# First chunk of three tiles, and the second chunk's x requested earlier

## The diff under test

The chunks are now 3, 3, 4, 4, 4, 2, 4, 4, 4 tiles. The first tile's value products stand in the pair of score buffers, the second and third in the two accumulators, and no fourth tile follows; the second group of the second chunk's scores waits for the first tile's rows (x1 at 1). The first two loads of the second chunk's x wait for V's first block, where they waited for the fifth. Counts, buffers and the places of the halo's work are moved to fit.

```diff
-TILES = (4, 3, 4, 4, 3, 2, 4, 4, 4)
+TILES = (3, 3, 4, 4, 4, 2, 4, 4, 4)
...
-HALO_AT = (4, 5, 7, 8, 9, 11, 12, 13)
+HALO_AT = (3, 4, 6, 7, 8, 10, 11, 12)
...
-                return pso[t] if t < 2 else ps_s01 if t == 2 else pso[(t + 1) % 2]
+                return ps_s01 if t == 0 else pso[(t + 1) % 2]
...
-                return xr[q % 2] if q in (2, 3) else xa[q % 2]
+                return xr[0] if q == 2 else xa[q % 2]
...
                 def load_x(c, i):
...
-                    if q >= 4:
-                        e.wait_ge(a["l1"], q - 1)
+                    if q >= 3:
+                        e.wait_ge(a["l1"], 2 if q == 3 else q - 1)
...
                 def load_res(t):
...
-                        e.wait_ge(a["l1"], t + 3)
+                        e.wait_ge(a["l1"], 3)
...
                 load_x(0, 2)
-                load_x(0, 3)
...
-                e.wait_ge(a["vld"][4], 16)
+                e.wait_ge(a["vld"][0], 16)
                 load_x(1, 0)
                 load_x(1, 1)
                 for c in range(NCH):
                     if c + 1 < NCH:
+                        if c == HALO_END:
+                            e.wait_ge(a["hm"], 1)
+                            e.dma_start(out=hacc[0:1, :], in_=xh[0:1, :]).then_inc(a["hx"], 16)
...
                         if c == HALO_END:
-                            e.wait_ge(a["hm"], 1)
-                            e.dma_start(out=hacc[0:1, :], in_=xh[0:1, :]).then_inc(a["hx"], 16)
...
                         if g == 33:
-                            e.wait_ge(a["x1"], 3)
+                            e.wait_ge(a["x1"], 1)
...
                         if t >= 3:
-                            e.wait_ge(a["x1"], t - 2 if t < 5 else t - 1)
+                            e.wait_ge(a["x1"], t - 1)
```

More of the change, by code:

```diff
@@ L185, in x_at @@
             def x_at(q):
-                return xr[q % 2] if q in (2, 3) else xa[q % 2]
+                return xr[0] if q == 2 else xa[q % 2]
             def st_of(q):
-                return st2[q % 2] if q in (2, 3) else st1[q % 2]
+                return st2[0] if q == 2 else st1[q % 2]
             def x_sem(q):
-                return a["xb"][q % 2] if q in (2, 3) else a["xa"][q % 2]
+                return a["xb"][0] if q == 2 else a["xa"][q % 2]
             def x_rows(c, i):
@@ L332, in a_pool @@
                 load_k(0)
-                for i in range(4):
+                for i in range(3):
                     item(0, i)
@@ L391, in a_tensor @@
                     if c == 0:
-                        e.wait_ge(a["tc"], 4)
+                        e.wait_ge(a["tc"], 3)
                     else:
@@ L411, in a_tensor @@
                             for h in range(2):
-                                m = e.matmul(pso[0][0:1, h * 512:(h + 1) * 512], ones,
+                                m = e.matmul(pso[1][0:1, h * 512:(h + 1) * 512], ones,
                                              hacc[:, h * 512:(h + 1) * 512], start=True, stop=True)
@@ L464, in norm @@
                     if c == 1:
-                        e.wait_ge(a["tp"], 4)
+                        e.wait_ge(a["tp"], 3)
                     if c >= 2:
@@ L569, in item @@
                     x = x_at(q)
-                    e.wait_ge(x_sem(q), 16 * (1 if q < 4 else q // 2))
-                    if q >= 4:
-                        e.wait_ge(a["l1"], q - 1)
+                    e.wait_ge(x_sem(q), 16 * (1 if q < 3 else (q + 1) // 2))
+                    if q >= 3:
+                        e.wait_ge(a["l1"], 2 if q == 3 else q - 1)
                     moments(st, x[0:n, 0:512], x[0:n, 512:1024], n)
@@ L618, in halo_stats @@
                     e.wait_ge(a["hm"], 1)
-                    moments(sth, pso[0][0:1, 0:512], pso[0][0:1, 512:1024], 1)
+                    moments(sth, pso[1][0:1, 0:512], pso[1][0:1, 512:1024], 1)
                     e.scalar_tensor_tensor(out=sth[0:1, 14:15], in0=sth[0:1, 34:35], scalar=EPS / S,
@@ L625, in halo_rows @@
                     e.wait_ge(a["hn"], 1)
-                    e.scalar_tensor_tensor(out=hacc[0:1, :], in0=pso[0][0:1, :], scalar=sth[0:1, 15:16],
+                    e.scalar_tensor_tensor(out=hacc[0:1, :], in0=pso[1][0:1, :], scalar=sth[0:1, 15:16],
                                            in1=hacc[0:1, :], op0=ALU.mult, op1=ALU.add
@@ L634, in halo_row_stats @@
                                     scalar2=None, op0=ALU.add).then_inc(a["hv"], 1)
-                for i in range(4):
+                for i in range(3):
                     item(0, i)
-                for i in range(1, 4):
+                for i in range(1, 3):
                     e.wait_ge(a["tp"], i + 1)
```

## The program it belongs to

```python
def attn(x):                       # K: 4096 x 1024, V: 4096 x 1024
    g = gelu(x @ K.T)              # exact gelu
    w = g / norm(g, axis=-1) * sqrt(4096)
    return w @ V
def ffn(x):                        # x_prev: the row before, zero at a sequence's start
    xr = mu_r * x + (1 - mu_r) * x_prev
    xk = mu_k * x + (1 - mu_k) * x_prev
    return sigmoid(xr @ W_r.T) * (square(relu(xk @ W_k.T)) @ W_v.T)
x = x + layernorm(attn(layernorm(x)))
x = x + layernorm(ffn(layernorm(x)))
```

## Baseline

| | before |
|---|---|
| median of 3 runs (lowest) | 1283.81 us (1283.1) |
| profiled execution: own time, span | 1282.02 us, 1281.0 us |
| spans of the cores | 1274.4 to 1281.0 us |
| mean granted clock of the cores | 0.992 to 0.996 |
| TensorE matmul busy | 1236.5 us (97%), 5990 matmuls |
| VectorE, ScalarE, GpSimd busy | 661.6, 549.6, 184.2 us |

### Its profile

The page is one execution under the profiler, slowest core; times in us unless marked ns, Lnnn a source line. Parts: engine busy times, 40 slices in busy tenths (PEclk is TensorE's granted clock), DMA queues, the critical chain, the costliest instruction groups (busy, mean ns, idle before and its releaser), DMA issues.

```text
span 1281.0 us, 18853 instructions; the slowest of 8 cores (1274.4 to 1281.0 us)
## 1 busy us (share of the span) xinstructions
PE 1236.5 (97%) x5990; PEld 587.1 (46%) x5990; DVE 661.6 (52%) x1131; ACT 549.6 (43%) x870; POOL 184.2 (14%) x298
## 2 busy tenths in 40 slices
PE   4998799999999999989999999999999999999997
PEld 2443354444444455474444444444444444444443
DVE  3421664654652674353543452342748677667745
ACT  3631481571274155172741571264144344534442
POOL 5000211211210221111101110101102111211111
PEclk9999899999999999999999999999999999999999
DMA  9997614204212221223222212212995456436341
GB/s 163 161 170 167 215 59 107 83 33 106 84 59 58 83 83 51 82 75 107 75 67 83 82 34 75 83 42 45 181 233 144 120 108 164 135 97 133 99 132 67
DMA packets 99107, 132.70 MB, mean 104 GB/s; under 512 B 68369, under 2 KB 68369, under 8 KB 97218
## 3 DMA queue, kind: packets, MB, share of 16 engines
q1 hardware_dynamic: 92578, 108.17, 30.1%
q0 software_dynamic: 6288, 23.07, 11.3%
q10 hardware_dynamic: 144, 0.26, 0.1%
HBM read 96.55 MB, written 41.98 MB: 108 GB/s over the span
## 4 chain that ended last, share of the span: by engine, by line
PE 84%; another core or an unknown queue 7%; DMA 3%; DVE 3%; issue 1%; ACT 1%; POOL 0%; SPq 0%; DVEq 0%; ACTq 0%; POOLq 0%
PE ps_s L404 29%; PE ps_o L375 28%; PE ps_r L841 9%; PE ps_v L811 9%; PE ps_k L827 8%; DMA xa<-xin 1%; DMA x1d<-xres 1%; DVE st L559 0%; DVE st L560 0%; PE ps_m L448 0%; DVE xr L763 0%; DMA xres<-xin 0%; DVE xres L591 0%; DVE xk L759 0%
## 5 line engine op out<-in xcount | busy, mean ns | idle before, releaser
L404 PE MATMUL ps_s<-lnT,K_sb 128*128 128x512 bf16 (+3 forms) x2304 | 447.9, 357 | 5.9 <-ACT gT L519 4.8
L375 PE MATMUL ps_o<-V_sb,gT 128*128 128x512 bf16 x1984 | 435.5, 381 | 12.4 <-DVE xres L591 9.2
L404 PEld LDWEIGHTS ps_s<-lnT,K_sb 128*128 128x128 bf16 x2304 | 225.4, 98 | 227.7 <-issue 11.8
L375 PEld LDWEIGHTS ps_o<-V_sb,gT 128*128 128x128 bf16 x1984 | 194.5, 99 | 247.3 <-issue 18.5
L657 DVE TENSOR_TENSOR acc<-acc,sq 128x512 f32<-128x512 f32 (+3 forms) x270 | 171.0, 633 | 180.9 <-ACT sq L499 176.5
L519 ACT ACTIVATE gT<-ps_s 128x512 bf16<-128x512 f32 (+3 forms) x288 | 157.4, 547 | 137.2 <-PE ps_s L404 136.8
L277 POOL TENSOR_TENSOR st<-st,mhalf 128x1 f32<-128x1 f32 x97 | 72.6, 748 | 733.0 <-DVE st L584 278.7
L499 ACT ACTIVATE sq<-gT 128x512 f32<-128x512 bf16 (+3 forms) x288 | 164.9, 575 | 5.8 <-DVE acc L657 4.0
L475 ACT ACTIVATE xres<-xres,st 128x1024 f32<-128x1024 f32 x32 | 36.7, 1148 | 211.4 <-POOL st L280 204.4
L811 PE MATMUL ps_v<-Wv_sb,kact 128*128 128x512 bf16 x512 | 115.7, 379 | 0.0
L841 PE MATMUL ps_r<-Wr_sb,xr 128*128 128x512 bf16 x512 | 115.7, 379 | 0.0
(11 more groups left out here) (78 smaller groups left out, 649.1 us busy)
## 6 DMA issues: line engine op xcount, KB each, us to landing
xres<-xin SPq DMA_DIRECT2D x34, 512.0 KB, 3.7
x1d<-xres SPq DMA_DIRECT2D x32, 512.0 KB, 3.1
x1b<-x1d SPq DMA_DIRECT2D x32, 512.0 KB, 5.0
out<-ob SPq DMA_DIRECT2D x31, 512.0 KB, 2.9
xa<-xin SPq DMA_DIRECT2D x30, 512.0 KB, 4.3
V_sb<-vv POOLq DMA_DIRECT2D x8, 1024.0 KB, 73.0
ln2d<-ln2b SPq DMA_DIRECT2D x32, 256.0 KB, 2.2
K_sb<-kT POOLq DMA_DIRECT2D x7, 1024.0 KB, 29.4
```

Source lines behind the costliest of these rows:

```text
L375: m = e.matmul(out_of(t)[:, h * 512:(h + 1) * 512], gT[:, kt * 512 + i * 128:kt * 512 + (i + 1) * 128], V_sb[:, kt * D + h * 512:kt * D + ...
L404: m = e.matmul(pss[g % 3][:, 0:n], K_sb[:, kt * D + d * 128:kt * D + (d + 1) * 128], lnT[:, d * 512:d * 512 + n], start=(d == 0), stop=(d ...
```

## On the chip

Slower: a run takes 1.6% more time than it did.

| | before | changed |
|---|---|---|
| median (lowest) of 5 runs | 1283.85 us (1283.1) | 1305.66 us (1302.56) |
| profiled execution: own time, span | 1282.02, 1281.0 us | 1303.31, 1302.3 us |
| median span of the cores of each die | 1277.9, 1277.6 us | 1296.9, 1299.2 us |
| TensorE matmul busy | 1236.5 us (97%) | 1242.8 us (95%) |

The ratio is 1.0157, 95% interval 1.0142 to 1.0171: slower by about 20 us. The direction was forecast; the size was not (1296 us, range to 1304).

A forecast was written before the change was run, and what follows sets the result against it. The DMA stream of K, then V, was taken to bound the kernel up to about 120 us, TensorE after that. +13.3 - 11.4 + 11.5 gave +13 us at most, taken as +12: 1296 us, range 1286 to 1304.

The forecast's parts named there:

- The fourth tile's scores, 13.3 us of TensorE work: First chunk: leaving out 256 score matmuls takes 13.3 us off, not won because TensorE waits for K and V; returns later.
- The wait of 9.24 us ahead of the fourth tile's value products: First chunk's end: this wait is saved, with about 2.2 us of half clock behind it, as x is done early.
- V's last block still lands near 120 us: First chunk's value products: V's arrival stays near 120 us, so the three tiles again end near 126 us.
- A new wait for the second chunk's first gelu: Second chunk's start: scores fill three buffers while gelus queue on ScalarE; about 9.5 us idle and 2 us of half clock.
- The sum: Whole kernel: +13.3 - 11.4 + 11.5 = +13 us at most, some of it from V's pace; +12 taken.
- The other side, 1281 us: First and second chunk: early products keep pace with V, ScalarE's rows end before buffers fill; no chance of its own given.

## Afterwards

### Why the change made it slower, and where the prediction fell short

The main cause is the chunk of three itself. With the second chunk's x requested at its old place, behind V's fifth block, the chunk of three alone took 1.0152 of the time before (1.0137 to 1.0167), as much as the whole change (1.0157); in the four-tile kernel, the early request alone took 0.9984. With three tiles the TensorE waits in the first chunk for K and V, so the fourth tile's scores, left out there, win nothing. And without the fourth tile's value products (64 matmuls, 15.51 us before) nothing covers the time in which the first tiles' rows, the second chunk's transposes and the loads behind them are done; in the kernel before, the second chunk's scores started behind these products without a wait. The three-tile kernel waits, and does the tile's work later all the same.

- **The fourth tile's scores, 13.3 us of TensorE work, win nothing where they are left out and come back later.** This held. The TensorE waited 10.5 us for K, where the kernel before had no such wait, and 11.1 us for V instead of 2.3; with 13.3 us of matmuls put back, their result thrown away, the wait for K went and the one run that can be compared took 1.0157 of the time before, no more than without them. The prediction called this stage bound by the K and V stream before already; there the TensorE was busy for all of the stretch from 45 to 60 us, so the two were about level, and the stream set the pace once the scores were fewer. The 13.3 us are a little low: in a later chunk 256 such matmuls take 55.42 us, a quarter of which is 13.9.
- **The wait of 9.24 us ahead of the fourth tile's value products goes, and some 2.2 us of half clock behind it.** This held: the chain from the first tile's statistics to its rows was as long as before (131.51 to 137.44 us), and the TensorE waited 1.27 us for it.
- **V's last block still lands near 120 us, and the three tiles' value products again end near 126 us.** This is the step that failed. On the slowest core V's last block landed at 126.7 us instead of 120.4 and the products ended at 134.86 us instead of 126.19; over the eight cores the median end was 131.0 us (129.4 in a second trace), against 124.8 before. The prediction had priced the early x only for the wait that it shortens, and put at nothing the transfers that it sets free to run inside the V stream: two tiles of residual rows and four transposes, issued at 101 to 102 us instead of 125. With only these held back until V had landed, V's last block came at 118.8 us in the median of the cores instead of 124.6, the products ended at 124.3 us, and the kernel took 1.0134 of the time before, an interval of 1.0119 to 1.0150 that overlaps that of the whole change (1.0142 to 1.0171). The term missing was 8.7 us on the slowest core, 7.5 of them V's seventh block and 1.2 more half clock behind the wait for it. It is not a cost of its own on top of the chunk, since most of it moves to another wait (4.18 us for the transposes with them held back; 9.40 us with x requested at its old place).
- **A new wait for the second chunk's first gelu, 9.5 us idle and 2 us of half clock in all.** This held in mechanism and about in size: from the end of the value products at 134.86 us to 150.11 us, where the scores run on, lie 15.25 us, in which four groups of 1.31 us are done, so 10.0 us are lost. With the first gelus taken ahead of the first tiles' second norms (three ahead of the first, six ahead of the next) the kernel took 1297.9 us instead of 1302.2 on the same chip.
- **The sum.** With the missed term it is 13.3 - 11.4 + 8.7 + 10.0 = 20.6 us, against 21.3 us between the spans. The forecast took 12 from a sum of 13.4 without it, rounding the wrong way. That the median of 1305.66 us lies only 1.7 us above the range is owed to the range's width.
- **The other side, 1281 us,** needed products that keep pace with V and gelus that don't wait. Neither came: V was waited for six times, and the first gelu for 6.56 us.

That the transfers of SyncE's queue and GpSimd's V stream hold each other up is shown from both ends: the four transposes took 7.54 us to issue before and 26.58 us inside the V stream, and V's last block came 5.8 us earlier (median of the cores) with them and the residual rows held back. The Trainium skill, "DMA: Bandwidth & Descriptors", section "Issuing engines are not separate DMA queues", says that transfers started by the scalar, sync or gpsimd engine run on the same 16 DMA engines and interleave; the trace agrees, with a DMA share of 1.14 in the stretch from 120 to 127 us, in which the last of V and the transposes are both under way.

### What to carry to other kernels

Work that a stage does while it waits for data costs little: before taking it out, look at whether the wait list of that stage will fill with the stream that feeds it, and count what the work covers behind it. And when a request is moved forward, follow everything that its arrival releases (here six more transfers), and ask what stream they will run into.

### What the runs showed of the hardware

Transfers of two queues delayed each other. Four transposes and two tiles of rows, run inside the V stream, moved the landing of V's last block by 5.8 us and the end of the value products by 5 to 7 us in the median of the cores, and the transposes took 10.0 us to land in the median instead of 4.2. The rows' bytes alone come near this delay: by an estimate two times 512 KB take 5.3 us at the 198 GB/s that the DMA engines moved from 114 to 120 us. What share the transposes have in it wasn't separated.

A granted half clock followed some waits and not others: the value products behind the 3.19 us wait took 3.57 us for eight matmuls and those behind a 1.08 us wait took 1.89. The length of the wait doesn't decide it alone: behind the 2.58 us wait of the four-tile kernel with x early several cores ran at the full clock (13.97 us for 64 matmuls) and the slowest did not (15.66 us). Half-clock pieces are better taken from rows than from the length of a wait.
